# A post-norm wavelet-attention and SwiGLU layer on 8 cores: Haar transform moved ahead of the projections, token groups in a pipeline, token-major out- and down-projection

## The chip, the cores and the metric

One Trainium2 chip, all 8 cores, each with its own 2048 of the 16384 tokens and all of the weights; the cores exchange nothing. The metric is the device time of the slowest core, in microseconds (us). On each core TensorE (PE) multiplies, VectorE (DVE), ScalarE (ACT) and GpSimd (POOL) do the rest, and 16 DMA engines move data for queues that SyncE (SP) and GpSimd issue. PEld is TensorE's weight load, which runs beside its matmuls.

## The reference, cut to what matters

```python
qkv = query @ W_qkv.T + b_qkv                       # 1024 features
q, v = qkv[..., :D], qkv[..., 2*D:]                 # the middle third (k) is not used
cq, cv = _haar_wavedec(q, 3), _haar_wavedec(v, 3)   # along the tokens, blocks of 8
prod = [cq[j]*weight_q[:, j] * cv[j]*weight_v[:, j] for j in range(3)] + [cq[3]*cv[3]]
a = prod[0]
for d in prod[1:]:
    a = _haar_idwt_step(a, d)
x = _layernorm(x + a @ W_out.T + b_out)
h = silu(x @ wg.T) * (x @ wu.T)                     # 3072 hidden, weights int8 / 127
x = _layernorm(x + h @ wd.T)
```

One Haar step takes sums and differences of neighbouring tokens, times 0.7071; it acts on tokens alone, and the projections on features alone.

## The kernel before

Everything is feature-major: 128 features in the partitions, tokens along the row, so that a norm's mean and variance are sums over partitions. Tokens are 4 groups of 512 (`TG`), features 8 chunks of 128 (`NCH`). Four stages follow one another.

1. `_load_x_and_cast` loads the core's whole x (8.4 MB) and casts it to bf16. `proj_chunk0` works through chunk 0 as x arrives (L427, L437).
2. For each further chunk, `proj_chunk` (L367) projects q and v for all 2048 tokens, ScalarE copies the result out with the bias (L374), and `mixer` (VectorE, helper lines L266 and L285) does the Haar transform, the products and the inverse on q and v together. `stream_slab` (L353) loads one weight slab after the other from f32 to bf16 on GpSimd's queue; `wo` goes on to a DRAM copy, `wos`.
3. `wout_group` (L517) does the out-projection, eight chunks for each token group, with slabs of `wos` loaded anew for every group; `_wout_tail` adds the bias (L529), x and takes the squares. `ln_group` gets mean and mean square by matmuls with a matrix of 1/1024 (L594, L600, 16 matmuls for a group), then Ln and Exp on ScalarE (L614, L617), and `_emit_norm` does two operations a chunk.
4. Feed-forward, for two token groups at a time: 24 hidden chunks of gate and up (L781), Silu (L790), product (L795), with `wgu` slabs (L760); then eight output chunks of the down-projection, 24 matmuls each (L814), with `wd` slabs loaded for each group (L805), a copy out (L824), the residual, a copy to bf16 (L834) and squares. `ln2_stages` spreads the second norm over later steps; that of the last group comes after the last matmul.

A planner (`_Plan`) puts every operation on its engine's queue in program order and sets the semaphore waits from reads and writes. Nothing is reordered: an instruction that waits holds what stands behind it on its engine. An accumulation into one PSUM bank (`pb`) is one operation with one semaphore step.

## Time and profile before

| | us |
|---|---|
| median of 3 runs (785.21 to 786.59) | 786.51 |
| span of the profiled execution, slowest core | 784.7 |
| spans of its eight cores | 779.6 to 784.7 |
| TensorE busy | 712.2 |
| VectorE busy | 319.9 |
| ScalarE busy | 195.2 |
| GpSimd busy | 66.2 |

The page gives no device time for the profiled execution beside its span; the median of the runs is 1.8 us above the span. Busy time of TensorE includes pipelined matmuls whose ends are modelled, so the pace is read from long stretches of the chain of waits.

### The profile page before, as it was taken

The page shows a single profiled execution, that of the slowest core. Times are in us where ns is not written, and L with a number is a line of the kernel's source. Part 1 is how long each engine was busy: PE and PEld are TensorE (multiplying, and loading weights), DVE is VectorE, ACT ScalarE, POOL GpSimd, SP SyncE. Part 2 cuts the span into 40 slices and gives each one's busy share as a digit, 9 for nine tenths or more (in the row PEclk, how much of TensorE's full clock was granted, in tenths as well). Part 3 has the DMA queues.
Part 4 walks back from the last instruction along what each step waited for, and adds up shares of the span by engine and source line. Part 5 has one row for each costly group of instructions (what it writes and reads, how often), then busy time and mean ns, then how long its engine had stood idle before and what let it go on. Part 6 is the DMA issues. An engine that isn't in the chain of part 4 may idle for free.

```text
span 784.7 us, 9878 instructions; the slowest of 8 cores (779.6 to 784.7 us)
## 1 busy us (share of the span) xinstructions
PE 712.2 (91%) x3200; PEld 316.9 (40%) x3200; DVE 319.9 (41%) x524; ACT 195.2 (25%) x295; POOL 66.2 (8%) x115
## 2 busy tenths in 40 slices
PE   1699999886967999999999999999999999999980
PEld 0244444432423444444444444444444444444430
DVE  0248888757557521221221225433322211121546
ACT  1253434123322311111111232331111111123220
POOL 2011110000001011110110101001101111010000
PEclk9899999978879999999999999999999999999996
DMA  8934434243203122122252437223332225233512
GB/s 212 284 68 82 81 64 113 80 134 108 68 0 107 56 80 81 61 75 81 81 188 81 161 122 225 84 81 116 99 108 81 81 81 188 78 143 141 175 54 107
DMA packets 34513, 84.56 MB, mean 108 GB/s; under 512 B 4768, under 2 KB 4768, under 8 KB 33440
## 3 DMA queue, kind: packets, MB, share of 16 engines
q0 software_dynamic: 21696, 60.82, 26.1%
q1 hardware_dynamic: 12768, 23.11, 8.8%
q8 instruction: 28, 0.46, 0.2%
q14 instruction: 21, 0.17, 0.1%
HBM read 54.56 MB, written 10.49 MB: 83 GB/s over the span
## 4 chain that ended last, share of the span: by engine, by line
PE 82%; DVE 9%; DMA 4%; issue 2%; ACT 2%; SPq 0%; DVEq 0%; ACTq 0%; POOLq 0%
PE pb L781 42%; PE pb L814 21%; PE pb L367 11%; DVE t_sc L266 5%; DMA t_X<-x 4%; PE pb L594 3%; PE pb L600 2%; PE pb L517 1%; PE pb L427 1%; DVE t_fsc L266 1%; DVE t_ntmpbf L266 1%; DVE t_ntmp L266 1%; ACT t_sc L443 1%; DMA t_sc<-wgu 0%; DVE t_sc L285 0%
## 5 line engine op out<-in xcount | busy, mean ns | idle before, releaser
L781 PE MATMUL pb<-t_sc 128*128 128x512 bf16 x1536 | 333.6, 380 | 4.7 <-DMA t_sc<-wgu 4.7
L781 PEld LDWEIGHTS pb<-t_sc 128*128 128x128 bf16 x1536 | 150.6, 98 | 187.2 <-issue 7.1
L814 PE MATMUL pb<-t_h,t_mix 128*128 128x512 bf16 x768 | 166.4, 379 | 2.6 <-DVE t_h L795 2.6
L795 DVE TENSOR_TENSOR t_h<-pb,t_sg 128x512 bf16<-128x512 f32 x96 | 66.3, 691 | 232.2 <-PE pb L781 229.4
L790 ACT ACTIVATE t_sg<-pb 128x512 f32<-128x512 f32 x96 | 57.1, 597 | 254.0 <-PE pb L781 245.7
L814 PEld LDWEIGHTS pb<-t_h,t_mix 128*128 128x128 bf16 x768 | 75.0, 98 | 93.7 <-issue 3.6
L266 DVE TENSOR_TENSOR t_sc<-t_sc 128x512 bf16<-128x512 bf16 (+3 forms) x144 | 82.9, 576 | 55.3 <-ACT t_sc L834 28.6
L367 PE MATMUL pb<-t_sc 128*128 128x512 bf16 x448 | 97.0, 379 | 1.4 <-ACT t_sc L374 1.4
L760 POOL DMA_DIRECT2D t_sc<-wgu x48 | 33.8, 704 | 400.7 <-PE pb L781 290.9
L367 PEld LDWEIGHTS pb<-t_sc 128*128 128x128 bf16 x448 | 43.8, 98 | 54.5 <-issue 1.8
L517 PE MATMUL pb<-t_mix,t_sc 128*128 128x512 bf16 x256 | 57.8, 387 | 2.1 <-DVE t_mix L266 2.1
L374 ACT ACTIVATE t_sc<-pb,t_bias 128x512 bf16<-128x512 f32 x56 | 38.4, 687 | 56.1 <-PE pb L367 33.4
L824 ACT ACTIVATE t_dtmp<-pb 128x512 f32<-128x512 f32 x32 | 19.0, 595 | 91.6 <-PE pb L814 91.6
L594 PE MATMUL pb<-t_sc,t_ones 128*128 128x512 bf16 x64 | 21.5, 497 | 20.6 <-DVE t_sc L266 18.1
L427 PE MATMUL pb<-t_sc 128*128 128x512 bf16 x56 | 19.2, 518 | 23.0 <-ACT t_sc L321 18.6
L517 PEld LDWEIGHTS pb<-t_mix,t_sc 128*128 128x128 bf16 x256 | 25.5, 100 | 33.7 <-issue 4.9
L266 DVE TENSOR_TENSOR t_X<-t_dtmp,t_sc 128x512 f32<-128x512 f32 x16 | 11.1, 692 | 57.8 <-ACT t_dtmp L824 57.8
L805 POOL DMA_DIRECT2D t_mix<-wd x32 | 17.0, 536 | 158.3 <-PE pb L814 158.3
L529 ACT ACTIVATE t_fsc<-pb,t_bias 128x512 f32<-128x512 f32 x32 | 19.7, 691 | 19.2 <-PE pb L517 16.9
L266 DVE TENSOR_TENSOR t_sc<-t_fsc,t_X 128x512 bf16<-128x512 f32 x32 | 22.1, 690 | 4.3 <-ACT t_fsc L529 1.6
L427 PEld LDWEIGHTS pb<-t_sc 128*128 128x128 bf16 x56 | 6.8, 123 | 34.9 <-issue 32.4
L594 PEld LDWEIGHTS pb<-t_sc,t_ones 128*128 128x128 bf16 x64 | 7.1, 116 | 32.7 <-issue 28.8
(44 smaller groups left out, 249.7 us busy)
## 6 DMA issues: line engine op xcount, KB each, us to landing
t_sc<-wgu POOLq DMA_DIRECT2D x48, 512.0 KB, 3.6
...
y<-t_X SPq DMA_DIRECT2D x8, 512.0 KB, 2.9
y<-t_fsc SPq DMA_DIRECT2D x8, 512.0 KB, 2.8
...
```

Of the source, the lines that this page charges most:

```text
L266: (lambda e, out=out, i0=i0, i1=i1, op=op: e.tensor_tensor(out=out, in0=i0, in1=i1, op=op), tuple(reads), tuple(writes)))
L367: lambda e, bank=bank, k=k, g=g, wbf=wbf: e.matmul(pb[bank], wbf[:, 128 * k:128 * (k + 1)], rhs_ap[:, k * TOK + g * TG: k * TOK + (g + 1) ...
L374: (lambda e, bank=bank, g=g, c=c, dst_ap=dst_ap, bcol=bcol: e.activation(out=dst_ap[:, g * TG:(g + 1) * TG], in_=pb[bank], func=AF.Identit ...
L427: (lambda e, bank=bank, k=k, g=g, wap=wap: e.matmul(pb[bank], wap[:, 128 * k:128 * (k + 1)], xbf[:, k * TOK + g * TG: k * TOK + (g + 1) * TG],
L517: lambda e, bank=bank, k=k, g=g, wbf=wbf, s=start, st=stop, ks=ks: e.matmul(pb[bank], wbf[:, 128 * k:128 * (k + 1)], mix[:, k * TOK + g * ...
L529: (lambda e, bank=bank, tmp=tmp, oc=oc: e.activation(out=tmp, in_=pb[bank], func=AF.Identity, bias=bias3[:, oc, 2:3], scale=1.0), (r_pb[ba ...
L594: parts.append((lambda e, c=c, bm=bm: e.matmul(pb[bm], ones_ap, bfap[:, c * TG:(c + 1) * TG], start=(c == 0), stop=(c == NCH - 1)), (r_one ...
L760: GQ.dma(lambda e, hc=hc, par=par: e.dma_start(out=_wgu_slot_ap(par).rearrange("p (w f) -> p w f", f=1024), in_=wgu_d[hc].rearrange("w p f ...
L781: lambda e, bank=bank, wsel=wsel, k=k, g=g, wgubf_ap=wgubf_ap: e.matmul(pb[bank], wgubf_ap[:, wsel * 1024 + 128 * k: wsel * 1024 + 128 * ( ...
L790: (lambda e, gbank=gbank, sgap=sgap: e.activation(out=sgap, in_=pb[gbank], func=AF.Silu, bias=0.0, scale=S_DEQ), (r_pb[gbank],), (r_sg[pid ...
L795: (lambda e, hsl=hsl, sgap=sgap, ubank=ubank: e.tensor_tensor(out=hsl, in0=pb[ubank], in1=sgap, op=ALU.mult), (r_pb[ubank], r_sg[pidx]), ( ...
L814: lambda e, bank=bank, hc=hc, gi=gi, wdbf_ap=wdbf_ap: e.matmul(pb[bank], wdbf_ap[:, 128 * hc:128 * (hc + 1)], h[:, hc * 1024 + gi * TG: hc ...
```

## The change

- The host gives x twice: feature-major in pieces of 256 features and 512 tokens (`xf`), and token-major (`xt`). Within a group of 512 tokens the order is such that each Haar step joins contiguous halves.
- `haar` transforms x itself, on VectorE, before the projections; the projections then give the coefficients of q and v. The coefficients' factors and biases go into ScalarE's four pieces (`q_scale`) and one piece on VectorE (`q_times_v`). `unhaar` does the inverse for four chunks at a time.
- `wq`, `wv`, `wo` and later `wd` stay in SBUF. The DRAM copy `wos` is gone.
- Each token group runs through the eight chunks; a chunk of a group is a slot. `todo` hangs the out-projection and norm of the group before into the slots (`tile_at`): `wout` and `ln1_a` in one slot, `ln1_b` and `ln1_c` in the next, `turn` in the one after.
- Out- and down-projection give 128 tokens by 512 features (`wout`, `down`): activations are the stationary operand, weights move. Norms are bn_stats and bn_aggr over the row on VectorE, Sqrt on ScalarE, reciprocal on VectorE.
- `turn` transposes x1 back to feature-major by eight TensorE transposes into one bank and a copy. GpSimd adds the out-projection's bias to `xt` (`add_bout`).

`stats_of` is bn_stats on each half of a tile and bn_aggr. `down` makes two accumulations of 24 matmuls ahead of the lines shown. After `load_x(1)` stand the two loads of `wo`, then `load_xt` and `add_bout` of tiles 0 to 3. After the loop over `down(0)` to `down(7)` come `gate_up(1, hc)` for all hidden chunks, and `down(8)` to `down(15)`.

The core of the diff (old code that goes is named above):

```diff
+    def load_x(g):
+        for pr in range(4):
+            DQ.dma(lambda e, g=g, pr=pr: e.dma_start(out=xb[pr], in_=xf_d[4 * g + pr]),
+                   (), (r_x[pr],))
+    def load_xt(t):
+        DQ.dma(lambda e, t=t: e.dma_start(out=xt[t % 4], in_=xt_d[t]), (), (r_xt[t % 4],))
+    load_w(0)
...
+    load_w(1, (r_x[1],))
+    for c in range(2, 8):
+        load_w(c, (r_x[3],))
+    DQ.dma(lambda e: e.dma_start(out=bout, in_=bout_d), (r_x[3],), (r_bout,))
+    def haar(g, pr):
...
+        tt(s1, xv[:, :, 0:256], xv[:, :, 256:512], ALU.add, [r_x[pr]], [rt])
+        tt(hv[:, :, 256:512], xv[:, :, 0:256], xv[:, :, 256:512], ALU.subtract, [r_x[pr]], [ro])
+        tt(s2, s1[:, :, 0:128], s1[:, :, 128:256], ALU.add, [rt], [rt])
+        tt(hv[:, :, 128:256], s1[:, :, 0:128], s1[:, :, 128:256], ALU.subtract, [rt], [ro])
+        tt(hv[:, :, 0:64], s2[:, :, 0:64], s2[:, :, 64:128], ALU.add, [rt], [ro])
+        tt(hv[:, :, 64:128], s2[:, :, 0:64], s2[:, :, 64:128], ALU.subtract, [rt], [ro])
+    def q_scale(c, bank):
...
+        ident_act(q[:, 0:64], z[:, 0:64], rr, ww, bias=b8[:, c:c + 1], scale=al3[:, c, 0:1])
+        ident_act(q[:, 64:128], z[:, 64:128], rr, ww, scale=al3[:, c, 1:2])
+        ident_act(q[:, 128:256], z[:, 128:256], rr, ww, scale=al3[:, c, 2:3])
+        ident_act(q[:, 256:512], z[:, 256:512], rr, ww, scale=S1)
+    def q_times_v(c, i, bank):
+        po = prod[:, 512 * c:512 * (c + 1)]
+        stt(po[:, 0:64], pb[bank][:, 0:64], b8[:, 8 + c:9 + c], qs[i][:, 0:64], ALU.add, ALU.mult,
+            [r_pb[bank], r_qs[i], r_al], [r_prod[c]])
+        tt(po[:, 64:512], pb[bank][:, 64:512], qs[i][:, 64:512], ALU.mult,
+           [r_pb[bank], r_qs[i]], [r_prod[c]])
+    def unhaar(g, hf):
...
+        tt(a2[:, :, 0:64], pv[:, :, 0:64], pv[:, :, 64:128], ALU.add, rp, [r_it])
+        tt(a2[:, :, 64:128], pv[:, :, 0:64], pv[:, :, 64:128], ALU.subtract, rp, [r_it])
+        tt(a1[:, :, 0:128], a2, pv[:, :, 128:256], ALU.add, rp + [r_it], [r_it])
+        tt(a1[:, :, 128:256], a2, pv[:, :, 128:256], ALU.subtract, rp + [r_it], [r_it])
+        tt(mv[:, :, 0:256], a1, pv[:, :, 256:512], ALU.add, rp + [r_it], [ro])
+        tt(mv[:, :, 256:512], a1, pv[:, :, 256:512], ALU.subtract, rp + [r_it], [ro])
+    def add_bout(t):
+        i = t % 4
+        gp(lambda e: e.tensor_tensor(out=xt[i], in0=xt[i], in1=bout, op=ALU.add),
+           (r_xt[i], r_bout), (r_xt[i],))
+    def wout(t):
+        g, tc = t // 4, t % 4
+        for hf in range(2):
+            bank = 4 + hf
+            P.op("tensor", "pe", 1, *[
+                (lambda e, k=k, hf=hf, bank=bank: e.matmul(
+                    pb[bank], mix[g % 2][:, 512 * k + 128 * tc:512 * k + 128 * (tc + 1)],
+                    wo[:, 1024 * k + 512 * hf:1024 * k + 512 * (hf + 1)],
+                    start=(k == 0), stop=(k == 7)),
+                 (r_mix[g % 2][k // 4], r_wo[k // 4]), (r_pb[bank],)) for k in range(8)])
+    def rstd_of(si):
+        s = st[:, 24 * si:24 * (si + 1)]
+        act(lambda e: e.activation(out=s[:, 14:15], in_=s[:, 13:14], func=AF.Sqrt,
+                                   bias=eps[:, 0:1], scale=1.0), [r_st[si], r_eps], [r_st[si]])
+        dve(lambda e: e.reciprocal(out=s[:, 15:16], in_=s[:, 14:15]), [r_st[si]], [r_st[si]])
+        stt(s[:, 16:17], s[:, 12:13], -1.0, s[:, 15:16], ALU.mult, ALU.mult,
+            [r_st[si]], [r_st[si]])
+    def ln1_a(t):
+        i = t % 4
+        for hf in range(2):
+            sl = xt[i][:, 512 * hf:512 * (hf + 1)]
+            tt(sl, pb[4 + hf], sl, ALU.add, [r_pb[4 + hf], r_xt[i]], [r_xt[i]])
+        stats_of(i, i)
+    def ln1_b(t):
+        rstd_of(t % 4)
+    def ln1_c(t):
...
+        ident_act(x1t[:, D * t:D * (t + 1)], xt[i], [r_xt[i], r_st[i]], [r_x1t[t]],
+                  bias=s[:, 16:17], scale=s[:, 15:16])
+    def turn(t):
...
+            (lambda e, c=c: e.transpose(ptr[:, 128 * c:128 * (c + 1)],
+                                        x1t[:, D * t + 128 * c:D * t + 128 * (c + 1)], ident),
+             (r_x1t[t], r_id), (r_pb[7],)) for c in range(8)])
...
+        dve(lambda e: e.tensor_copy(dst, srcv), [r_pb[7]], [r_x1f[t]])
+    def load_wgu(hc):
+        i = wgu_rr[0] % 4
...
+    def down(t):
...
+            stt(sl, pb[bank], S_DEQ2, x1t[:, D * t + 512 * hf:D * t + 512 * (hf + 1)],
+                ALU.mult, ALU.add, [r_pb[bank], r_x1t[t]], [r_xt[i]])
+            dve(lambda e, hf=hf, sl=sl: e.bn_stats(out=s[:, 6 * hf:6 * (hf + 1)], in_=sl),
+                [r_xt[i]], [r_st[i]])
+        dve(lambda e: e.bn_aggr(out=s[:, 12:14], in_=s[:, 0:12]), [r_st[i]], [r_st[i]])
+        rstd_of(i)
+        dve(lambda e: e.tensor_scalar(out=xt[i][:, 0:512], in0=xt[i][:, 0:512],
+                                      scalar1=s[:, 15:16], scalar2=s[:, 16:17],
+                                      op0=ALU.mult, op1=ALU.add), [r_xt[i], r_st[i]], [r_xt[i]])
+        ident_act(xt[i][:, 512:1024], xt[i][:, 512:1024], [r_st[i]], [r_xt[i]],
+                  bias=s[:, 16:17], scale=s[:, 15:16])
+        store_toks.append(DQ.dma(lambda e: e.dma_start(out=y_d[t], in_=xt[i]), (r_xt[i],), ()))
+    def tile_at(slot, t):
+        at(slot, lambda: (wout(t), ln1_a(t)))
+        at(slot + 1, lambda: (ln1_b(t), ln1_c(t)))
+        at(slot + 2, lambda: turn(t))
+    for pr in range(4):
+        haar(0, pr)
+    load_x(1)
...
+    for g in range(NG):
+        for c in range(NCH):
+            slot = 8 * g + c
...
+                for si in range(2):
+                    proj_mm(g, c, si, range(8), 2 * (c % 2) + si)
+            i = q_scale(c, 2 * (c % 2))
+            q_times_v(c, i, 2 * (c % 2) + 1)
+            if c % 2 == 0 and g + 1 < NG:
+                haar(g + 1, c // 2)
+                if c == 6 and g + 2 < NG:
+                    load_x(g + 2)
+            if c % 4 == 3:
+                unhaar(g, c // 4)
+            run(slot)
+            if c == 7:
+                for tc in range(4):
+                    t = 4 * g + tc
+                    tile_at(8 * (g + 1) + (2 * tc + 1 if g < NG - 1 else tc + 1), t)
+                    if g < NG - 1:
+                        at(8 * (g + 1) + 2 * tc + 2,
+                           lambda t=t: (load_xt(t + 4), add_bout(t + 4)))
+    run(32)
+    slots = [load_wgu(hc) for hc in range(3)]
+    for hc in range(HCN):
...
+        gate_up(0, hc, slots[hc])
+        if hc > 0:
+            run(32 + hc)
...
+        if hc >= 8 and hc % 2 == 0:
+            load_wd((hc - 8) // 2)
+    slots = [load_wgu(hc) for hc in range(3)]
+    for t in range(8):
+        down(t)
...
```

## Rows read from the trace of the kernel before

**Rows 1.** The page, busy us, share of the span and instructions of each engine

```profile
PE 712.2 (91%) x3200; PEld 316.9 (40%) x3200; DVE 319.9 (41%) x524; ACT 195.2 (25%) x295; POOL 66.2 (8%) x115
```

**Rows 2.** Chain of waits, in order: start us, duration us, engine, tile, line

```profile
4.32 27.57 DMA t_X<-x
52.21 89.96 PE pb L367 x416
239.26 3.49 DMA t_sc<-wgu
255.09 158.87 PE pb L781 x736
722.50 36.27 PE pb L814 x168
...
780.93 0.69 DVE t_fsc L266
```

**Rows 3.** Windows: stretch, busy us of each engine, clock, DMA share, GB/s

```profile
10.00:20.00 10.00, 3.57 (x8) 1.04 (x8) 0.33 (x1) 1.91 (x1) 0.00 (x0) 1.00 1.00 327
20.00:30.00 10.00, 5.66 (x14) 2.08 (x15) 0.89 (x1) 3.71 (x2) 0.00 (x0) 0.88 1.00 341
...
52.00:97.00 45.00, 44.79 (x208) 20.37 (x209) 39.06 (x56) 19.13 (x28) 4.76 (x9) 1.00 0.42 81
```

**Rows 4.** Windows of 3 us at two gaps of TensorE, same columns

```profile
156.00:159.00 3.00, 2.67 (x9) 1.18 (x10) 1.18 (x3) 2.19 (x4) 0.00 (x0) 0.73 0.42 98
...
168.00:171.00 3.00, 2.49 (x6) 0.87 (x7) 0.55 (x2) 0.00 (x0) 0.00 (x0) 0.50 0.00 0
```

**Rows 5.** Timeline of TensorE: start, duration, count [idle before, releaser]

```profile
52.21 4.04 PE L367 MATMUL pb<-t_sc 128*128 128x512 bf16 x18 [1.37 <-ACT t_sc L374]
...
156.33 8.75 PE L517 MATMUL pb<-t_mix,t_sc 128*128 128x512 bf16 x32 [2.09 <-DVE t_mix L266]
168.51 3.57 PE L594 MATMUL pb<-t_sc,t_ones 128*128 128x512 bf16 x8 [3.43 <-DVE t_sc L266]
171.88 3.15 PE L600 MATMUL pb<-t_sc,t_ones 128*128 128x512 bf16 x8
```

**Rows 6.** Groups by line, weight loads: busy us, mean ns, idle before

```profile
L781 PEld LDWEIGHTS pb<-t_sc 128*128 128x128 bf16 x1536 | 150.6, 98 | 187.2 <-issue 7.1
```

**Rows 7.** Groups by line and shape, VectorE: busy us, mean ns

```profile
L266 DVE TENSOR_TENSOR t_ntmpbf<-t_sc,t_rbf 128x512 bf16<-128x512 bf16 x32 | 13.3, 417 | 0.0
L266 DVE TENSOR_TENSOR t_mix<-t_sc 128x1024 bf16<-128x1024 bf16 x16 | 11.1, 693 | 1.7
...
L266 DVE TENSOR_TENSOR t_ntmp<-t_X,t_rr 128x512 f32<-128x512 f32 x16 | 11.0, 688 | 0.8
...
L285 DVE SCALAR_TENSOR_TENSOR t_sc<-t_sc,t_alpha 128x256 bf16<-128x256 bf16 x16 | 7.7, 484 | 1.7
...
L285 DVE SCALAR_TENSOR_TENSOR t_sc<-t_sc,t_alpha 128x512 bf16<-128x512 bf16 x8 | 6.0, 750 | 0.8
...
L636 DVE CAST t_mrbf<-t_mr 128x512 bf16<-128x512 f32 x4 | 1.8, 451 | 0.0
...
L266 DVE TENSOR_TENSOR t_cons<-t_cons 128x1 f32<-128x1 f32 x4 | 0.6, 159 | 3.4 <-ACT t_cons L293 3.1
```

**Rows 8.** The same for ScalarE

```profile
L790 ACT ACTIVATE t_sg<-pb 128x512 f32<-128x512 f32 x96 | 57.1, 597 | 254.0 <-PE pb L781 245.7 <-DVE t_sc L266 5.4 <-DVE t_ntmp L266 2.9
L374 ACT ACTIVATE t_sc<-pb,t_bias 128x512 bf16<-128x512 f32 x56 | 38.4, 687 | 56.1 <-PE pb L367 33.4 <-DVE t_sc L266 21.6
...
L321 ACT ACTIVATE t_sc<-t_X 128x2048 bf16<-128x2048 f32 x4 | 7.5, 1905 | 23.2 <-DMA t_X<-x 23.2
```

**Rows 9.** The same for GpSimd

```profile
L262 POOL MEMSET t_ones<- 128x128 bf16 x1 | 0.2, 204 | 0.0
L262 POOL MEMSET t_cons<- 128x1 f32 x2 | 0.2, 98 | 0.5 <-POOLq L121 0.4
```

**Rows 10.** DMA issues: count, KB each, median us from issue to landing

```profile
t_sc<-wgu POOLq DMA_DIRECT2D x48, 512.0 KB, 3.6
...
y<-t_X SPq DMA_DIRECT2D x8, 512.0 KB, 2.9
```

More of the change, by code:

```diff
@@ L19 @@
 TG = 512
+NT = 16
 HCN = 24
@@ L219, in _build_nc @@
+    ptr = nc.alloc_psum_tensor("ptr", [128, 1024], BF16).ap()
     sems = {}
[L220 removed]
+    for s in (["pe", "act", "dve", "gp"]
               + [f"dq{i}" for i in range(_DMA_POOL)]
[L222 to L223 removed]
+              + [f"gq{i}" for i in range(_DMA_POOL)]):
         cm = nc.semaphore(s)
@@ new lines, in R @@
+    def R(*olds):
+        return _Res().inherit(*olds)
+    r_feat, r_al, r_eps, r_id, r_bout = R(), R(), R(), R(), R()
+    r_x = [R() for _ in range(4)]
+    r_ht = [R(), R()]
+    r_hx = [[R() for _ in range(4)] for _ in range(2)]
+    r_wq = [R() for _ in range(8)]
+    r_wv = [R() for _ in range(8)]
+    r_wo = [R() for _ in range(2)]
+    r_qs = [R() for _ in range(3)]
+    r_prod = [R() for _ in range(8)]
+    r_it = R()
+    r_mix = [[R(), R()] for _ in range(2)]
+    r_xt = [R() for _ in range(4)]
@@ new lines, in _build_nc, with dve, act, gp @@
+    r_st = [R() for _ in range(4)]
+    r_x1t = [R() for _ in range(NT)]
+    r_x1f = [R() for _ in range(NT)]
+    r_pb = [R() for _ in range(8)]
+    def dve(fn, reads, writes):
+        P.op("vector", "dve", 1, (fn, tuple(reads), tuple(writes)))
+    def act(fn, reads, writes):
+        P.op("scalar", "act", 1, (fn, tuple(reads), tuple(writes)))
+    def gp(fn, reads, writes):
+        P.op("gpsimd", "gp", 1, (fn, tuple(reads), tuple(writes)))
+    def tt(out, i0, i1, op, reads, writes):
+        dve(lambda e: e.tensor_tensor(out=out, in0=i0, in1=i1, op=op), reads, writes)
@@ new lines, in stt, with ident_act @@
+    def stt(out, i0, sc, i1, op0, op1, reads, writes):
+        dve(lambda e: e.scalar_tensor_tensor(out=out, in0=i0, scalar=sc, in1=i1,
+                                             op0=op0, op1=op1), reads, writes)
+    def ident_act(out, in_, reads, writes, bias=0.0, scale=1.0):
+        act(lambda e: e.activation(out=out, in_=in_, func=AF.Identity,
+                                   bias=bias, scale=scale), reads, writes)
+    def load_x(g):
+        for pr in range(4):
+            DQ.dma(lambda e, g=g, pr=pr: e.dma_start(out=xb[pr], in_=xf_d[4 * g + pr]),
+                   (), (r_x[pr],))
@@ new lines, in _build_nc @@
+    al3 = al.rearrange("p (c k) -> p c k", k=3)
+    S3 = 2.0 ** -4.5
+    S2 = 2.0 ** -3
+    S1 = 2.0 ** -1.5
+    for j, s in ((0, S3), (1, S3), (2, S2)):
+        stt(al3[:, :, j], f6[:, :, j], s, f6[:, :, 3 + j], ALU.mult, ALU.mult,
+            [r_feat], [r_al])
+    stt(b8[:, 0:8], feat[:, 48:56], 8.0, al3[:, :, 0], ALU.mult, ALU.mult,
+        [r_feat, r_al], [r_al])
+    dve(lambda e: e.tensor_single_scalar(out=b8[:, 8:16], in_=feat[:, 56:64], scalar=8.0,
+                                         op=ALU.mult), [r_feat], [r_al])
@@ new lines, in _build_nc, with at, run @@
+    todo = {}
+    def at(slot, fn):
+        todo.setdefault(slot, []).append(fn)
+    def run(slot):
+        for fn in todo.pop(slot, ()):
+            fn()
+    def tile_at(slot, t):
[5 more added lines that the diff above has]
+    load_x(1)
+    GQ.dma(lambda e: e.dma_start(out=wo[:, 0:4096].rearrange("p (k f) -> p k f", k=4),
+                                 in_=wo_d[0:4].rearrange("k p f -> p k f")), (), (r_wo[0],))
@@ L844, in _build_nc @@
+    slots = [load_wgu(hc) for hc in range(3)]
+    for t in range(8):
+        down(t)
+    for hc in range(HCN):
+        if hc + 3 < HCN:
+            slots.append(load_wgu(hc + 3))
+        gate_up(1, hc, slots[hc])
+    for t in range(8, 16):
+        down(t)
+    assert not todo
     for (ssem, sval) in store_toks:
```

827 lines of the change are left out of this document (176 added, 651 removed).

## Prediction

> **What bounds the kernel now.** I read the page's busy shares first: TensorE is at work for 91% of a span of 784.7 us [rows 1]. Then the chain of waits, which cuts that span into three parts [rows 2]. The front runs to 243.1 us, where the first weights of the feed-forward part have landed: x arrives until 32 us, the projections run from 52.2 us without a break, the out-projection follows with norm statistics between its groups. The middle, from 243.1 to 758.8 us, is feed-forward matmuls end to end: 736 in 158.87 us, so 0.216 us each, and 16 of them, the unit of everything below, take 3.45 us. The tail is the last norm: from 758.8 us to the end, 25.9 us, mostly VectorE. Next I read the windows for the transfers (327 and 341 GB/s with the engines fully busy [rows 3]), and windows and TensorE's timeline for what a gap does [rows 4, 5]. After a gap of 2.09 us, 32 matmuls took 8.75 us where the pace gives 6.9: 1.8 us lost. After one of 3.43 us the next 16 took until 175.0 us, 6.5 for 3.45: 3.1 us lost, at a granted clock of 0.50 (1.2 of 2.4 GHz). After one of 1.37 us, 18 took 4.04 us for 3.9: nothing.
>
> The middle can hardly change: both kernels have the same 2304 matmuls of 512 columns there. So the change is decided in the front and the tail.
>
> **The front after, first stretch: transfers.** The haar transform of x now precedes the projections, and all weights of the projections stay in SBUF; a group of 512 tokens passes through at a time. TensorE's first group is only 128 matmuls (27.6 us), but it needs all projection weights. Up to the first out-projection tile these must land: x of group 0 (2.1 MB), wq and wv (8.4 MB, read as f32), the bias tile (0.5), x of group 1 (2.1), four token-major x tiles (2.1), and wo (4.2), which stands last on GpSimd's queue. x of group 2 (2.1) is on SyncE's queue beside it. Together 21.5 MB. What does a load cost that turns f32 into bf16? In the window 52 to 97 us each chunk of 64 matmuls (13.8 us) reads three slabs of 0.52 MB and stores one of 0.26, 1.84 MB at the larger side; at a share of 0.42 this is 1.84 MB in 5.8 us, 317 GB/s [rows 3]. So I count the larger side, at 330 GB/s: 65 us, from 3.5 us on, 68.5 us. The out-projection of tile 0 can do its first four matmuls before the second half of wo, and needs 12 after it: 2.6 us. I put its end at 71 us; if group 2's x comes later it is 66, and with TensorE at 1.2 GHz 74. Of the 176 matmuls then done 38 us are work: the gain from a smaller first load of x (before, 27.6 us of the chain [rows 2]) is spent again on weights.
>
> **Second stretch: a chain through four engines.** From there one tile is finished in every second slot (a slot is one chunk of projections, 3.45 us): out-projection in odd slots, statistics and norm after it, transposes in the next odd slot, ahead of the next tile's out-projection on TensorE's in-order queue. TensorE's work for one tile is 2 x 3.45 for two chunks, 3.45 for the out-projection and the eight transposes. A transpose is not in this trace: by columns it is a quarter of a matmul (8 x 0.054 = 0.43 us), at most a whole one (1.73); I take the weight load before each, 98 ns [rows 6], 0.8 us. That is 11.15 us per tile.
>
> But the transposes wait for x1, and that is behind VectorE's own queue. From the end of a tile's out-projection: add, add, two bn_stats and bn_aggr end at about 2.5 us (0.69 each for 512 f32 [rows 7]; bn_stats is not in the trace, between 0.42 as the bf16 add and 1.3 as one that takes twice the f32 time; I take 0.69). The next chunk ends at 3.45. Then, in program order, VectorE does:
> - the product of that chunk: 64 columns with a scalar (484 ns at 256, 750 at 512, so 1.04 ns a column, 0.28) and 448 without (0.62): 0.9;
> - the haar step for the next group, which stands ahead of the norm's two small instructions: two of 512, two of 256, two of 128 f32, by the same slope 2 x (0.69 + 0.42 + 0.29) = 2.8;
> - reciprocal and shift: 0.16 each, as the smallest row, with waits 0.45.
>
> Only then can ScalarE write x1: 1024 elements, 1.05 by the slope between 597 at 512 and 1905 at 2048 with its fixed part, and two pointer operands at 0.09 each (687 against 597 [rows 8]), 1.25. (ScalarE's four pieces of q, 0.3 to 0.4 each by the same rows, 1.5 us a chunk, run under that chunk's v matmuls; those of the next chunk stand behind the waiting x1 and delay its product, which is not on this chain.) Three crossings between engines are 0.25. Then transposes 0.8 and the next out-projection 3.45. The period is 3.45 + 0.9 + 2.8 + 0.45 + 1.25 + 0.25 + 0.8 + 3.45 = 13.35 us, so TensorE stands still for 2.2 us in each. The nearest gap in the trace is the one of 2.09 us, which cost 1.8; I take 2.0 (bounds 0, as after 1.37 us, and 3.1) and get 15.35. The inverse haar in every second odd slot adds 2 x (0.28 + 0.42 + 0.69) = 2.8 us of VectorE's time (bf16 adds, 0.28 by the slope between 417 at 512 and 693 at 1024 [rows 7]). It makes the following statistics end 5.5 us after their tile instead of 2.5, which would add 2 us to every other period at full clock, but is absorbed when the tile itself is 2 us later; I add nothing.
>
> Haar steps lie in the even slots between the tiles 0 to 7: seven periods, 107 us. The four after that (tiles 8 to 11, group 3, with no haar left) are set by TensorE, 11.2 us, or by the late statistics behind the inverse haar, 12.9 and 12.5: 48 us. Tile 11's out-projection ends at 71 + 107 + 48 = 226 us.
>
> **Third stretch: a stall that the order makes.** The feed-forward weights are issued on GpSimd behind its last bias add, of tile 15. This waits for that tile's x, whose buffer is freed by tile 11's x1. On the way: statistics 5, square root, reciprocal and shift 0.75, x1 1.35, the load of 0.5 MB 3.2 (2.9 for a store, 3.6 for a load of this size [rows 10]), the add, then 3.8 to the first weights (239.26 plus 3.49 and hops [rows 2]). GpSimd does no arithmetic on tiles now. Its memsets give 0.83 ns an element (204 ns at 128, 98 at 1 [rows 9]); two reads and a write would be 2.6 us for 1024, VectorE's rate 1.4; I take 2.6, GpSimd's own. The stall is 16.7 us, and nothing stands beside it on TensorE's queue. The Trainium skill, GPSIMD Engine Reference, section Elementwise — side-by-side cycle accounting, has 4497 ns for 2048 f32, which would be an estimate of 2.25 us here and a sum 0.35 us lower; no row shows it.
>
> So feed-forward starts at 242.7 us, where it now starts at 243.1.
>
> **The middle and the tail.** 2304 matmuls 497.4 us, the last four tiles' out-projection 13.8, five tiles' transposes 4, the cold restart 2, small waits 1: 518.2, against 515.7. The 128 statistics matmuls, the squares, and ScalarE's copies of the down-projection go. The down-projection's other operand order costs nothing on TensorE (24 of 512 columns for each half tile, as before); its VectorE work per tile, some 4.2 us, is hidden under 10.4 us of matmuls, and if it were not it would be late only once, at the end. The int8 loads of the down weights fall from 32 to 8. Silu and square root change ScalarE's table in the first slots; ScalarE has 11 us there for some 6 of work. The tail: after the last half tile scalar_tensor_tensor 0.75, bn_stats 0.69, aggregate 0.2, root, reciprocal, shift 0.75, the first half's scale 0.45 (as the cast of 512 [rows 7]), then ScalarE's half 0.8, which waits for it, and hops 0.6; the store and end 3.1 (as today from the last norm instruction's end at 781.6 us [rows 2]): 7.4 us, against 25.9.
>
> Sum: 242.7 + 518.2 + 7.4 = 768.3 us, against 784.7. The median of the runs, 786.5, stands 1.8 above that span; I carry it over: **770 us**.
>
> **The rivals.**
> - *The clock makes it slower.* TensorE's gap in each period costs what the longer gap cost, 3.1, and the four last periods, with gaps of 1 to 2 us, lose it too. Then 7 x 1.1 + 4 x 3.1 = 20 us more: 790. For it: TensorE fell to 0.50 after 3.43 us idle, and the small VectorE and ScalarE pieces may each be dearer than a slope says, which widens the gaps. Against: the 1.37 us gap cost nothing. It decides from 16 us above the 14 that I count, which is 2.8 us lost in each of 11 periods.
> - *TensorE paces the second stretch.* If VectorE's and ScalarE's share of the chain were 2.2 us shorter, the transposes would find x1 ready: 11 x 11.15 = 123 us in place of 155, and 738. Against it stand the rows for every piece; it needs the haar step nearly for nothing.
> - *The bias add blocks VectorE.* Where GpSimd's add of 2 us overlaps VectorE's inverse haar, VectorE would wait it out, in three or four of the periods, 2 us each: 776. This trace has no GpSimd arithmetic beside VectorE, so no row speaks for or against. The Trainium skill, SBUF — State Buffer, section SBUF: two separate sides, says that a GpSimd operation and a VectorE one with two SBUF inputs take a shared port pair in turn, each for a whole instruction; by that rule this case happens, and the add falls some 13 us after a tile, not on the haar step.
>
> **How the numbers follow.** The sum as it stands 0.50, the clock 0.28, TensorE pacing 0.10, the blocked VectorE 0.12. The first has its own range of 753 to 785, from 66 to 74 us for the first stretch, 0.43 to 1.73 us for transposes, 0 to 3.1 for a gap's cost. A measurement of this kernel tells some 0.2% from no change, 784.9 to 788.1 us. Faster: 0.44 of the first, 0.10 of TensorE pacing, 0.10 of the blocked VectorE, 0.02 of the clock: 0.66. Same: 0.03, 0.01 and 0.03: 0.07. Slower: 0.03, 0.01 and 0.23: 0.27. The range 745 to 800 leaves out most of TensorE pacing and the upper end of the clock.
>
> **What would show it.** The profile after should have its first out-projection tile near 71 us with the transfers fully busy until then; TensorE gaps of about 2 us ahead of the transposes in slots 11 to 23, filled by VectorE's haar step; none in group 3; one stall of 17 us ahead of the first feed-forward matmul, ended by the wgu load, near 242 us; and under 10 us after the last matmul. The sum fails most likely in the second stretch: by small instructions that cost other than the slopes say, by the clock, or by transfers that reach another rate with 4 KB rows.

## The result, and the profile after

The changed kernel takes 788.86 us (median of 20 runs) against 786.49 for the kernel before (20 runs): a ratio of 1.0033 [1.0024, 1.0043], 0.3% slower, where 770 and faster was forecast. Times here and below are medians of all executions; ratios leave out those in which one die ran at a lower clock and fell over 1% behind the other, or which took over 1.5% longer than the fastest of their kernel.

The busy shares, then windows by stage (columns as in [rows 1] and [rows 3]):

```profile
PE 692.0 (88%) x3200; PEld 312.0 (40%) x3200; DVE 299.8 (38%) x565; ACT 161.4 (21%) x301; POOL 89.2 (11%) x97
```

```profile
52.00:97.00 45.00, 31.14 (x128) 13.17 (x127) 31.39 (x50) 9.72 (x25) 11.86 (x5) 0.81 0.54 146
...
60.00:70.00 10.00, 8.40 (x27) 3.27 (x28) 8.96 (x12) 2.68 (x8) 6.22 (x3) 0.64 1.03 272
70.00:80.00 10.00, 9.21 (x44) 4.00 (x43) 8.58 (x14) 1.73 (x5) 3.29 (x2) 1.00 0.43 163
...
80.00:192.00 112.00, 80.03 (x371) 36.46 (x370) 70.78 (x144) 28.83 (x66) 15.64 (x7) 0.89 0.15 52
...
245.00:264.00 19.00, 0.00 (x0) 0.00 (x0) 6.61 (x12) 1.53 (x2) 5.88 (x6) 0.58 0.24 72
264.00:780.00 516.00, 515.64 (x2408) 234.42 (x2408) 141.38 (x252) 95.34 (x146) 37.64 (x52) 1.00 0.24 75
```

TensorE has 20 us less to do than in [rows 1] and the span is 2.5 us longer (787.2 against 784.7). Between 52 and 97 us it works 31 of 45 us, where it worked 44.8 before [rows 3]. The transfers are full until 70 us, as forecast (share 1.03 from 60 to 70 us, 0.43 behind it). Between 80 and 192 us, the second stretch, it works 80 of 112 us, and not at all from 245 to 264; from then on it never stops. In the chain of waits look for the inverse haar (`t_it`, L215), which stands in it in the second stretch and ahead of the stall:

```profile
49.08 9.33 DMA t_x<-xf
...
90.52 2.40 DVE t_it L215
...
243.62 2.39 DVE t_it L215
253.04 1.25 ACT t_x1t L222
254.35 3.39 DMA t_xt<-xt
260.15 3.72 DMA t_wgu<-wgu
264.12 16.12 PE pb L414 x64
```

Feed-forward starts at 264.1 us, 21 later than before (243.1, [rows 2]); the middle is 515.7 in both; the tail falls from 25.9 to 7.4. So 18.5 us are won at the end and 21 lost in the front. Against the forecast:

| stage | forecast | measured |
|---|---|---|
| first out-projection tile ends | 71 | 74.3 |
| seven periods with haar steps | 107 | 117.0 |
| four last periods | 48 | 52.8 |
| stall | 16.7 | 20.0 |
| middle | 518.2 | 515.7 |
| tail | 7.4 | 7.4 |
| span | 768.3 | 787.2 |

The periods (end of one tile's out-projection to that of the next) are 18.6, 17.4, 13.6, 19.9, 13.6, 20.2, 13.7, then 14.7, 10.9, 16.3, 10.8. They alternate: a long period follows each tile ahead of whose addition and statistics VectorE's queue has an inverse haar, that is tiles 1, 3, 5, 7 and 9; the others are called plain here, and the first, 18.6, has a cause of its own (below). TensorE's timeline shows the end of the first stretch, then a plain period's gap and a long one's; the columns are those of [rows 5]:

```profile
61.60 1.01 PE L287 MATMUL pb<-t_hx,t_wq 128*128 128x512 bf16 x2 [7.35 <-DVE t_hx L215]
...
71.73 2.75 PE L336 MATMUL pb<-t_wo,t_mix 128*128 128x512 bf16 x12 [0.79 <-DVE t_prod L218]
...
120.02 0.61 PE L377 MATMUL ptr<-t_id,t_x1t 128*128 128x128 bf16 x8 [2.67 <-ACT t_qs L222]
120.47 3.62 PE L336 MATMUL pb<-t_wo,t_mix 128*128 128x512 bf16 x16
...
137.69 1.01 PE L377 MATMUL ptr<-t_id,t_x1t 128*128 128x128 bf16 x8 [6.71 <-ACT t_qs L222]
138.50 5.46 PE L336 MATMUL pb<-t_wo,t_mix 128*128 128x512 bf16 x16
```

The gap of 2.67 us costs nothing behind it; that of 6.71 us is followed by transposes of 1.01 and an out-projection of 5.46 us in place of 0.61 and 3.62. What lies in the long gap is seen beside it, on VectorE and on GpSimd (the step at 68.03 us is from the end of the first stretch):

```profile
68.03 3.45 DVE L215 TENSOR_TENSOR t_mix<-t_it,t_prod 128x1024 bf16<-128x1024 bf16 x2
...
122.59 0.69 DVE L215 TENSOR_TENSOR t_it<-t_prod 128x256 bf16<-128x256 bf16 x2
123.38 2.95 DVE L215 TENSOR_TENSOR t_it<-t_it,t_prod 128x512 bf16<-128x512 bf16 x2
126.44 1.49 DVE L215 TENSOR_TENSOR t_mix<-t_it,t_prod 128x1024 bf16<-128x1024 bf16 x2
```

```profile
123.18 2.35 POOL L328 TENSOR_TENSOR t_xt<-t_xt,t_bout 128x1024 f32<-128x1024 f32 x1 [11.66 <-DMA t_xt<-xt]
```

The bias add runs from 123.18 to 125.53 us; the first 512-wide step of the inverse haar starts at 123.38 and the pair takes 2.95 us, where a free pair shows 0.95 in such a line (one alone is 0.43; [rows 7] has the same form at 417 ns). The groups by line and shape:

```profile
L345 DVE BATCH_NORM_STATS2 t_st<-t_xt 128x6 f32<-128x512 f32 x32 | 22.2, 694 | 3.3
...
L215 DVE TENSOR_TENSOR t_it<-t_it,t_prod 128x512 bf16<-128x512 bf16 x16 | 18.9, 1180 | 1.7
L215 DVE TENSOR_TENSOR t_mix<-t_it,t_prod 128x1024 bf16<-128x1024 bf16 x16 | 15.1, 942 | 1.7
...
L215 DVE TENSOR_TENSOR t_it<-t_prod 128x256 bf16<-128x256 bf16 x16 | 6.3, 394 | 1.7
```

Beside 426, 692 and 292 ns for the undisturbed instruction of each form (their medians) this is 16 x (0.754 + 0.250 + 0.102) = 17.7 us in which VectorE stood still: 5.7 on the one inverse haar between 62 and 71.5 us, which meets three adds, and 2.0 on each of six later ones. Beside an add, an addition with one input in PSUM and a bn_stats keep their 0.69 us. The prices that the forecast had to bound came out near: bn_stats 694 ns (0.69 forecast), transposes 0.61 us (0.8), and from the page's groups the add (2.6) and x1 (1.25):

```profile
L328 POOL TENSOR_TENSOR t_xt<-t_xt,t_bout 128x1024 f32<-128x1024 f32 x16 | 37.8, 2362 | 189.5 <-DMA t_xt<-xt 189.5
...
L222 ACT ACTIVATE t_x1t<-t_xt,t_st 128x1024 bf16<-128x1024 f32 x16 | 19.8, 1240 | 38.2 <-DVE t_st L218 38.2
```

### The profile page after: what moved, and what is told of

It reads as the page before. It is cut to its first block, busy times and chain, and to the rows that moved or that the text cites. A ratio compares the mean times of both kernels' runs of the same rounds, so it can differ in the third digit from the quotient of the medians.

```text
span 787.2 us, 9715 instructions; the slowest of 8 cores (780.3 to 787.2 us)
## 1 busy us (share of the span) xinstructions
PE 692.0 (88%) x3200; PEld 312.0 (40%) x3200; DVE 299.8 (38%) x565; ACT 161.4 (21%) x301; POOL 89.2 (11%) x97
## 4 chain that ended last, share of the span: by engine, by line
PE 74%; DVE 9%; DMA 7%; issue 6%; ACT 3%; POOL 1%; DVEq 0%; SPq 0%; ACTq 0%; POOLq 0%
PE pb L414 42%; PE pb L434 21%; PE pb L336 6%; PE pb L287 3%; DMA t_wv<-wv 3%; DMA t_x<-xf 3%; ACT t_qs L222 2%; DVE t_it L215 2%; DVE t_st L345 1%; DVE t_xt L215 1%; DVE t_ht L215 1%; PE ptr L377 1%; DVE t_hx L215 1%; DVE t_mix L215 1%; DVE t_prod L218 1%
## 5 line engine op out<-in xcount | busy, mean ns | idle before, releaser
L414 PE MATMUL pb<-t_x1f,t_wgu 128*128 128x512 bf16 x1536 | 335.0, 381 | 20.0 <-DMA t_wgu<-wgu 20.0
L414 PEld LDWEIGHTS pb<-t_x1f,t_wgu 128*128 128x128 bf16 x1536 | 150.7, 98 | 202.6 <-issue 23.4
L215 DVE TENSOR_TENSOR t_h<-pb,t_qs 128x512 bf16<-128x512 f32 x96 | 66.4, 691 | 269.0 <-PE pb L414 259.4
L434 PE MATMUL pb<-t_wd,t_h 128*128 128x512 bf16 x768 | 166.1, 379 | 0.0
L434 PEld LDWEIGHTS pb<-t_wd,t_h 128*128 128x128 bf16 x768 | 75.1, 98 | 90.6
L420 ACT ACTIVATE t_qs<-pb 128x512 f32<-128x512 f32 x96 | 57.2, 597 | 251.1 <-PE pb L414 251.0
L287 PE MATMUL pb<-t_hx,t_wq 128*128 128x512 bf16 x256 | 65.5, 396 | 25.9 <-DVE t_hx L215 17.7
L336 PE MATMUL pb<-t_wo,t_mix 128*128 128x512 bf16 x256 | 66.0, 416 | 0.8 <-DVE t_prod L218 0.8
L287 PE MATMUL pb<-t_hx,t_wv 128*128 128x512 bf16 x256 | 64.5, 393 | 1.7 <-DMA t_wv<-wv 1.7
L328 POOL TENSOR_TENSOR t_xt<-t_xt,t_bout 128x1024 f32<-128x1024 f32 x16 | 37.8, 2362 | 189.5 <-DMA t_xt<-xt 189.5
L215 DVE TENSOR_TENSOR t_xt<-pb,t_xt 128x512 f32<-128x512 f32 x32 | 22.0, 689 | 18.0 <-PE pb L336 17.3
## 6 DMA issues: line engine op xcount, KB each, us to landing
t_wd<-wd POOLq DMA_DIRECT2D x8, 768.0 KB, 5.1
```

Source lines behind the costliest of these rows:

```text
L215: dve(lambda e: e.tensor_tensor(out=out, in0=i0, in1=i1, op=op), reads, writes)
L287: (lambda e, k=k: e.matmul(pb[bank], w[:, 1024 * c + 128 * k:1024 * c + 128 * (k + 1)], hx[g % 2][:, 512 * k:512 * (k + 1)], start=(k == 0 ...
L328: gp(lambda e: e.tensor_tensor(out=xt[i], in0=xt[i], in1=bout, op=ALU.add), (r_xt[i], r_bout), (r_xt[i],))
L336: (lambda e, k=k, hf=hf, bank=bank: e.matmul(pb[bank], mix[g % 2][:, 512 * k + 128 * tc:512 * k + 128 * (tc + 1)], wo[:, 1024 * k + 512 * ...
L414: (lambda e, k=k, ws=ws, g=g, b0=b0: e.matmul(pb[b0 + ws], wgu[wi][:, 1024 * ws + 128 * k:1024 * ws + 128 * (k + 1)], x1f[:, 4096 * g + 51 ...
L420: act(lambda e, b0=b0, si=si: e.activation(out=qs[si], in_=pb[b0], func=AF.Silu, bias=0.0, scale=S_DEQ), [r_pb[b0]], [r_sg[si]])
```

## The experiments

Each is the changed kernel with one edit, timed in three rounds unless said otherwise; ratios are to the kernel before.

**The feed-forward weight loads issued earlier.**

```diff
+            if slot == 24:
+                r_wgu.extend(R(r_x[i]) for i in range(4))
+                slots = [load_wgu(hc) for hc in range(3)]
...
-    slots = [load_wgu(hc) for hc in range(3)]
```

> The first three gate and up weights are issued at the start of token group 3 instead of behind the last bias add; the rest is the changed kernel. Theory A (the order of the queue makes the 20.0 us stall ahead of the feed-forward part, and nothing else is hidden under it): the first feed-forward matmul follows tile 11's out-projection at about 244 us, the time falls by 18 to 20 us, from 789 to about 770. Rival B (the late statistics of tile 11 and the late x of tile 15 only move, into the first slots of the feed-forward part): the gain is under 10 us and TensorE waits there for VectorE or ScalarE.

775.73 us, 0.9869 [0.9855, 0.9884], between the two theories: the stall is gone, but only 13 of its 20 us are won. TensorE's timeline at the start of feed-forward, on the slowest core:

```profile
255.35 9.87 PE L414 MATMUL pb<-t_x1f,t_wgu 128*128 128x512 bf16 x32 [2.21 <-ACT t_qs L420]
```

Silu of the first chunk is queued on ScalarE behind tile 11's norm, which waits for VectorE's inverse haar and statistics: part of the stall becomes this wait (2.2 us here, 5.3 on core 7), and behind it 32 matmuls take 9.87 us in place of 7.07. Besides, the cores of one die ran the second stretch (80 to 230 us) at a mean granted clock of 0.78 to 0.79 against 0.88 to 0.92 on the other.

**No bias add** (the out-projection's bias is left out; `add_bout` is not called).

> Leaves out the addition of the out-projection's bias on GpSimd, in all 16 tiles; nothing takes its place. It also frees the weights' issue, as in the run before. Theory A (GpSimd's add holds VectorE's inverse haar for about 2 us in each of its eight passes): every operation of the inverse haar takes 0.29, 0.43 or 0.69 us, the stretch from tile 0's to tile 11's out-projection shrinks by about 10 us from 169.7, and with the 19 us of the stall and 2 to 4 us in the first stretch the time is about 757. Rival B (the slow inverse haar operations have another cause, or are off the chain): they stay long, or the stretch stays within 3 us, and the time is about 769.

759.9 us, 0.9645 [0.9585, 0.9706]; the four executions lie between 754.9 and 764.4, and the profiled one (755.5) has a span of 753.9. The inverse haar by shape, on its slowest core, 7:

```profile
L215 DVE TENSOR_TENSOR t_mix<-t_it,t_prod 128x1024 bf16<-128x1024 bf16 x16 | 11.1, 692 | 1.7
L215 DVE TENSOR_TENSOR t_it<-t_it,t_prod 128x512 bf16<-128x512 bf16 x16 | 6.8, 425 | 1.7
```

All held time is gone, though only GpSimd's work was taken away. Tile 0 ends at 71.8 us; the seven periods are 18.6, 13.7, 13.6, 17.3, 13.7, 17.3, 13.6, together 107.8, the last four 47.1, and tile 11 ends at 226.7; feed-forward follows at once. Two long periods remain (17.3, behind tiles 3 and 5), while the one behind tile 1 has shrunk to a plain one:

```profile
129.47 0.61 PE L377 MATMUL ptr<-t_id,t_x1t 128*128 128x128 bf16 x8 [4.70 <-ACT t_qs L222]
129.91 5.30 PE L336 MATMUL pb<-t_wo,t_mix 128*128 128x512 bf16 x16
```

So the inverse haar, issued ahead of the norm, makes 2.0 us of further gap by itself (4.70 against 2.67), and this longer gap costs clock (5.30 for 3.62). The first period is as long without the add as with it. Its cause is x of group 2: the haar step that needs it stands on VectorE's queue ahead of tile 0's addition, and x lands only at 70.7 us:

```profile
70.82 0.69 DVE L215 TENSOR_TENSOR t_ht<-t_x 128x512 f32<-128x512 f32 x1 [4.89 <-DMA t_x<-xf]
```

Tile 0's addition starts at 74.94 us, 3 us after its out-projection has ended.

**Norm ahead of the haar step.** In even slots `run(slot)` is moved ahead of `haar`.

```diff
+            if c % 2 == 0:
+                run(slot)
             if c % 2 == 0 and g + 1 < NG:
                 haar(g + 1, c // 2)
```

> In even slots the norm's two small VectorE instructions and the write of x1 are put ahead of the haar step; the rest is the changed kernel. Theory A (TensorE waits for x1 because the haar step stands ahead of it): the gaps ahead of the transposes in the seven haar periods fall under 1 us, the periods go from 16.7 us on average to 12 to 13, and the time falls by 25 to 33 us, to about 760. Rival B (VectorE has too much work per period anyway, with the held inverse haar): the wait moves to the product or to the statistics, and the gain is under 10 us.

768.0 us, 0.9774 [0.9758, 0.9791]: 21 us are won, less than theory A's 25 to 33 and more than B's 10. On the slowest core:

```profile
136.67 0.61 PE L377 MATMUL ptr<-t_id,t_x1t 128*128 128x128 bf16 x8
137.11 3.62 PE L336 MATMUL pb<-t_wo,t_mix 128*128 128x512 bf16 x16
...
151.35 0.72 PE L377 MATMUL ptr<-t_id,t_x1t 128*128 128x128 bf16 x8 [3.71 <-ACT t_qs L222]
151.86 5.22 PE L336 MATMUL pb<-t_wo,t_mix 128*128 128x512 bf16 x16
```

The plain gap is gone altogether: a plain period is now 10.8 us, TensorE's own work. The long ones, 16.2 to 16.4 from tile 3 on, keep the inverse haar and the hold by the add. The stall stays at 19.9.

**The first stretch: loads that don't hold x's buffer.** The weight loads name x's buffer as something they read, so that x of group 1 waits for the last of them; here they wait for x of group 0 alone.

```diff
+    g_x = [R(), R()]
+    g_x[0].w, g_x[1].w = r_x[1].w, r_x[3].w
-    load_w(1, (r_x[1],))
+    load_w(1, (g_x[0],))
     for c in range(2, 8):
-        load_w(c, (r_x[3],))
+        load_w(c, (g_x[1],))
```

> The weight loads still start after x of group 0 has landed, but no longer count as readers of its buffer, so x of group 1 needn't wait for the last weight to land. Theory A (this wait holds SyncE's queue from 18 to 49 us, so that x of group 1 lands at 58 us and TensorE stands still for 7.4 us): tile 0's out-projection ends at about 69 us instead of 74.4, and the time falls by about 5 us. Rival B (the volume of the transfers sets that moment, whatever their order): it stays at 73 to 75, and so does the time.

793.71 us, 1.0097 [1.0081, 1.0112]: slower. x of group 1 comes sooner and `wo` later, since x of group 2 now competes with it:

```profile
74.27 4.12 PE L338 MATMUL pb<-t_wo,t_mix 128*128 128x512 bf16 x12 [3.33 <-DMA t_wo<-wo]
```

Tile 0 ends at 76 to 79 us, later than either theory had it. TensorE's stop of 7.35 us is gone, and its waits are now for weights. The transfers are full until 70 us in both runs, so in the main the volume that has to land sets this stretch, as the forecast had it; the order moves the wait, here onto `wo`, which lands at 74.1 us. The clock of six cores was lower in the second stretch too, so the 5 us of the time are not all due to this.

**Idle matmuls in the gaps, twice.** First twelve, into an unread bank, ahead of the transposes of tiles 0 to 10.

> The changed kernel with twelve idle matmuls (into a PSUM bank that nobody reads) ahead of the transposes of tiles 0 to 10, so that TensorE has work in the gap there. Theory A (TensorE's gaps cost its clock, but only the long ones of 4.8 to 6.7 us after the inverse haar slots): twelve matmuls take 2.6 us, the gaps that are left are 2 to 4 us, the transposes go from 1.01 back to 0.61 us and the out-projections behind them from 4.85-5.8 back to 3.62, five times 1.6 to 2.5 us: W0 to W11 from 169.7 to about 160, time about 778 us. Rival B (the low clock after these gaps has another cause, such as the chip's own limit): transposes and out-projections stay as slow, time 787 to 791 us.

795.52 us, 1.0109 [1.0087, 1.0131]. Both theories missed. On cores 2 to 5 twelve are too few: 4.08 us of the long gap remain, and cost as much.

```profile
134.39 1.01 PE L382 MATMUL ptr<-t_id,t_x1t 128*128 128x128 bf16 x8 [4.08 <-ACT t_qs L222]
135.19 5.96 PE L336 MATMUL pb<-t_wo,t_mix 128*128 128x512 bf16 x16
```

On the other four (0, 1, 6 and 7) the second stretch ran at the lower clock that six cores of the run before had shown (0.81, last section). So the test was repeated with 27, ahead of tiles 1, 3, 5 and 7 alone:

```diff
+        if t in (1, 3, 5, 7):
+            P.op("tensor", "pe", 1, *[
+                (lambda e, k=k % 16: e.matmul(pb[6], ident, wo[:, 512 * k:512 * (k + 1)],
+                                         start=True, stop=True),
+                 (r_id, r_wo[k % 16 // 8]), (r_pb[6],)) for k in range(27)])
```

> The changed kernel with 27 idle matmuls (5.9 us at the full clock, into a PSUM bank that nobody reads) ahead of the transposes of tiles 1, 3, 5 and 7 alone, where TensorE otherwise idles 4.8 to 6.7 us. Theory A (an idle gap of that length lowers TensorE's clock behind it, which costs 1.6 to 2.5 us each): on cores that run at the full clock the transposes there take 0.61 instead of 1.01 us, the out-projections 3.62 instead of 4.9 to 5.9, and the long periods fall from 20.2 to about 18.2: four times 2, 780 to 784 us. Rival B (the work done costs clock elsewhere: the level of 0.81 that the fills ahead of all tiles brought): periods rise by a fifth on some die, 788 to 796 us. Rival C (the gap has no part in it): transposes and out-projections as slow as before, 787 to 790.

786.77 us, 1.0013 [0.9999, 1.0028]. On the slowest core:

```profile
103.00 0.61 PE L382 MATMUL ptr<-t_id,t_x1t 128*128 128x128 bf16 x8
103.45 3.62 PE L336 MATMUL pb<-t_wo,t_mix 128*128 128x512 bf16 x16
...
147.94 0.61 PE L382 MATMUL ptr<-t_id,t_x1t 128*128 128x128 bf16 x8 [2.68 <-ACT t_qs L222]
148.39 5.30 PE L336 MATMUL pb<-t_wo,t_mix 128*128 128x512 bf16 x16
```

Where the fill stands, transposes and out-projection are back at full pace, and the three long periods behind it fall from 57.5 to 51 us in sum. But now gaps of 2.68 us, which had cost nothing on most cores, cost 1.7 in some places, and the time falls by 2 us only (788.86 to 786.77). The pace came back as theory A has it, its 780 to 784 us did not. So the long gaps do cost clock here (5.46 us for 3.62 without a fill), and filling them wins little of what the change loses.

**The bias by TensorE.** A ninth matmul of one row in each of the 32 sums, no add on GpSimd.

```diff
+                + [(lambda e, hf=hf, bank=bank: e.matmul(
+                    pb[bank], onesr[0:1, :], boutb[0:1, 512 * hf:512 * (hf + 1)],
+                    start=False, stop=True), (r_ones, r_boutb), (r_pb[bank],))])
```

> The changed kernel with the bias of the out-projection added by TensorE, as a ninth matmul of one row into each of the 32 sums, and no addition on GpSimd. Theory A (the GpSimd additions cost time because VectorE's two-input operations stand still while they run, some 17.7 us in all, and because the first load of feed-forward weights is queued behind one): the inverse haar's slots return to the period that the run without the bias had (17.3 instead of 19.9), the stall ahead of the feed-forward is near 0, and the 32 matmuls cost 0.2 us each, 6 us: 760 to 768 us. Rival B (it is only the stall that went, VectorE's standing still is hidden): periods stay at 19 to 20 us, time 775 us or more.

760.45 us, 0.9661 [0.9641, 0.9681], the time that theory A has. The whole computation is done here, without a GpSimd add. The periods are not split as A has it: on most cores the inverse haar's take 14.5 us and the others among the seven 16.1, together 30.6, near the 30.9 of the run without the bias (17.3 and 13.6). The one-row matmuls are dearer than written: a tile that TensorE paces takes 11.65 us in place of 10.8, so 0.43 each.

**Each addition done twice** (so the bias is added twice).

> The changed kernel with each addition of the bias on GpSimd done twice (the bias is added twice, so the result differs). Theory A (VectorE's two-input operations stand still as long as GpSimd adds): the hold of about 2 us per inverse haar grows to about 4.4 us, with some six inverse haar passes on the path, and the stall ahead of the feed-forward grows by 2.4 to 22.4: 800 to 806 us. Rival B (what costs is that the inverse haar is issued ahead of the norm, and the hold is hidden beside other work): the time grows by the 2.4 us of the stall alone, 790 to 792 us.

818.38 us, 1.0398 [1.0354, 1.0441]. Two adds now follow each other, and so do two held steps on VectorE:

```profile
131.67 2.35 POOL L328 TENSOR_TENSOR t_xt<-t_xt,t_bout 128x1024 f32<-128x1024 f32 x1 [8.61 <-DMA t_xt<-xt]
134.16 2.35 POOL L330 TENSOR_TENSOR t_xt<-t_xt,t_bout 128x1024 f32<-128x1024 f32 x1
```

```profile
131.26 3.03 DVE L215 TENSOR_TENSOR t_it<-t_it,t_prod 128x512 bf16<-128x512 bf16 x2
134.40 3.45 DVE L215 TENSOR_TENSOR t_mix<-t_it,t_prod 128x1024 bf16<-128x1024 bf16 x2
```

The pair on `t_it` (0.95 us when free) loses 2.1 us to the first add and the pair on `t_mix` (1.49) 2.0 to the second: two holds in place of one, and the stall grew to 22.5 us as written. The direction is as theory A says; the size, 29.5 us, is more than its 11 to 17. On the slowest core tile 0 ends 6 us later, the eleven periods take 18 us more and the stall 2.5. All eight cores of the profiled execution ran at a clock of 0.92 (0.96 in the changed kernel), and how much of the 18 us is the hold and how much the clock was not separated.

**All cures together**: bias by TensorE, `run(slot)` ahead of haar and inverse haar, weight loads at slot 24, tile 11's norm behind the first feed-forward chunk. **And the order alone**: the same with the bias on GpSimd as before.

```diff
+            if slot == 24:
+                r_wgu.extend(R(r_x[i]) for i in range(4))
+                slots = [load_wgu(hc) for hc in range(3)]
...
+            run(slot)
             if c % 2 == 0 and g + 1 < NG:
                 haar(g + 1, c // 2)
...
             if c % 4 == 3:
                 unhaar(g, c // 4)
-            run(slot)
...
-    run(32)
-    slots = [load_wgu(hc) for hc in range(3)]
...
-        if hc > 0:
-            run(32 + hc)
+        run(32 + hc)
```

> All the cures together: bias through TensorE, the norm and transposes of a slot issued ahead of the haar and the inverse haar of that slot, the first three feed-forward weight loads issued at slot 24, and the statistics of tile 11 issued behind the first feed-forward chunk instead of ahead of it. Theory A (what the change loses is the chain behind VectorE in the second stretch and the stall): W0 at 71, seven periods of 11.3 to 13 (85), the last four 45, W11 at 201, no stall, feed-forward and tail 524: 725 to 730 us. Rival B (the feed-forward gives the gain back, by its early waits for Silu and by a lower clock): the feed-forward and tail take 530 or more and the second stretch runs at 0.81: 740 to 750 us.

> As the run with all the cures, but with the bias added on GpSimd as in the changed kernel: only the order of issue is changed. Theory A (GpSimd's additions hurt only because they hold VectorE while TensorE waits for it; with the norm first, nothing on TensorE's path is held): within 8 us of the run with all the cures, 730 to 737 us. Rival B (the additions hold the norm's own additions and statistics too, or come late with the residual): 10 to 20 us above it, with gaps ahead of the transposes, 740 to 750 us.

All cures: 739.61 us, 0.9404 [0.9385, 0.9423]; near theory B's figure, but without what B rests on (feed-forward and tail take 524, the clock is 0.99). The second stretch is longer than A had it, 91 and 51 us on core 5 for 85 and 45, by the one-row matmuls and a gap of 1.9 us in every second period. The order alone: four executions of 730.2, 731.1, 743.9 and 746.7 us. The first two are in theory A's range; but both theories put this run behind the one with all the cures, and it is ahead: the bias on GpSimd beats the one on TensorE. It was run again in five rounds:

> The run with only the order of issue changed (norm and transposes ahead of haar and inverse haar, weight loads at slot 24, tile 11's statistics behind the first feed-forward chunk), once more and timed in five rounds. Theory: executions of 730 to 732 us as in the two undisturbed ones so far, a ratio to the kernel before of about 0.93; rival: the executions of 744 to 747 us, with a clock of 0.94 on a die, are as frequent as these, and the median of all lies near 738.

732.01 us, 0.932 [0.9306, 0.9334], with no execution above 733.4; of all eight of this kernel, six lie between 730 and 733.4. VectorE and GpSimd on core 5 of that run:

```profile
133.64 0.69 DVE L215 TENSOR_TENSOR t_xt<-pb,t_xt 128x512 f32<-128x512 f32 x1 [0.67 <-PE pb L336]
134.44 1.49 DVE L345 BATCH_NORM_STATS2 t_st<-t_xt 128x6 f32<-128x512 f32 x2
...
136.89 0.95 DVE L215 TENSOR_TENSOR t_it<-t_it,t_prod 128x512 bf16<-128x512 bf16 x2
```

```profile
133.11 2.36 POOL L328 TENSOR_TENSOR t_xt<-t_xt,t_bout 128x1024 f32<-128x1024 f32 x1 [9.02 <-DMA t_xt<-xt]
```

The add (133.11 to 135.47) now falls on the residual's addition, which has one input in PSUM, and on bn_stats, which has one input; both take their usual 0.69 us. The inverse haar comes after it and is free. Behind the first, 13.5, periods alternate between 13.0 or 13.2 and 10.8 us; the gap of 2 us that is left in the longer ones costs no clock:

```profile
142.40 0.61 PE L377 MATMUL ptr<-t_id,t_x1t 128*128 128x128 bf16 x8 [2.02 <-ACT t_qs L222]
142.84 3.62 PE L336 MATMUL pb<-t_wo,t_mix 128*128 128x512 bf16 x16
```

Tile 11 ends at 204.8 us, and feed-forward follows at once.

## Why the prediction was wrong

**The step that failed** is the bias add's hold on VectorE, which the sum put at nothing: it stood only in the rival "the bias add blocks VectorE", given 0.12 and priced at three or four periods of 2 us, 6 us in all. It happened, and in every part of the front. By core (the six whose records are whole in both runs, 1 to 5 and 7), tile 0 ends at 71.9 us on average with the add and 70.2 without; from there to tile 11 it is 169.0 with and 155.1 without; and 2 us of the stall are the inverse haar held at 243.62. Together this is 17.6 us of the 18.9 by which the span misses. The first part is the least sure, as single cores scatter by 4 us there; but the averages of the seven profiles with one add and the same loads at the start lie between 70.5 and 72.4, those of the three without an add between 69.6 and 70.2. The rival named the mechanism and sized it too small. Within the seven periods there were three such meetings, as it said, but at 3 us each (9.2 in all, the hold and the clock behind the longer gap). Not counted were two more in the last four periods (5.7), one in the stall, and the inverse haar at 62 us. That one, held for 5.7 us, cost only 2: TensorE reaches the out-projection at 69.9, and `wo` lands at 69.4. So it is chance that 17.6 is also near the 17.7 us of standing still.

The Trainium skill, SBUF — State Buffer, section SBUF: two separate sides, has the rule (a shared port pair, held for a whole instruction, by a VectorE operation with two SBUF inputs or by GpSimd). This trace agrees: 2.95 us for a pair of 0.95 beside an add of 2.35, and no hold for the operations with one input in SBUF (0.69 us beside an add as without). What was missing was a chance for the rule to match it.

**That the rest of the sum holds is luck.** Without the add, the run gives 71.8 for 71, 107.8 for 107, 47.1 for 48, and tile 11 at 226.7 for 226. But three errors cancel in the 107. "I add nothing" for the inverse haar was right behind tile 1, whose out-projection is itself late, and wrong behind tiles 3 and 5: 17.3, not 15.35. The clock's 2.0 us in every period was wrong the other way: the gap of 2.67 costs nothing where it follows a full period (13.6 measured, the chain alone was 13.35), and gaps of 4.7 to 6.7 cost 1.6 to 2.5. And the first period, 18.6, waits for x of group 2, which the chain did not have. Four periods of 13.6 or 13.7, two of 17.3 and one of 18.6 make what seven of 15.35 were to make. The pieces of a plain period were right to 0.3 us, and the case "the clock makes it slower" was not what happened: filling the gaps gave 2 us.

**First stretch**: 74.3 for 71. The volume was the right cause: the transfers are full until 70 us, and where x comes sooner the end comes later. On the slowest core `wo` lands at 69.4, near the 68.5 of the sum, but x of group 2 lands behind it (72.8 to 76.5), the case for which the forecast said 66. So the transfers were slower than the 330 GB/s counted, and the two errors cancel in part. That TensorE would stand still for 7 us at 54 because x of group 1 waits behind the weights was not seen; and on that core tile 0's second half waited for the inverse haar, held until 71.5, not for `wo`.

**Stall**: 20.0 for 16.7, the same chain: statistics end 7.9 us after the tile (5 forecast), 2 of it the hold; the add was 2.34 for 2.6 (the estimate of 2.25 by the Trainium skill's GPSIMD Engine Reference, section Elementwise — side-by-side cycle accounting, was nearer).

**Middle and tail**: 515.7 for 518.2 and 7.4 for 7.4 (the terms as written add up to 7.3). TensorE stops neither for the statistics nor for the down-projection's VectorE work.

**Where the expected gain went**: it is lost in the order of issue, which puts the inverse haar and not the norm beside the add. With `haar` and `unhaar` behind the norm, and the loads ahead of the add, the same instructions take 732 us.
